# Four edge passes of a graph network: edges in tiles across partitions, or in runs along them

## The chip, the cores and the metric

The kernel runs on one core of one Trainium2 chip. The time is the device time of one execution in microseconds, taken over three runs; a profile of one more execution shows every instruction.

## The reference

Four graph layers run over the same 6250 nodes of 64 features and the same 206,250 edges, sorted by target. After each layer the result is added to the node's features and normalised over the 64 features. With `src` and `dst` the ends of an edge:

- Layer 0: `agg[v] = sum of x[src] * rsqrt(out_deg[src] * in_deg[dst])` over the edges into v, then two linear layers with an exact gelu between.
- Layer 1: each edge has one of 8 types, which picks the weights of `z = x W[type]`; `e = relu(a_s . z[src] + a_d . z[dst])`, a softmax of e over the edges into v, and the sum of z[src] with those weights.
- Layer 2: the plain sum of x[src] over the edges into v, plus (1 + eps) x, then two linear layers with a relu between.
- Layer 3: the softmax form again, with 4 heads of 16 features, a leaky relu, and a term of its own for each edge, worked out from a 206,250 x 64 array.

So each layer is an edge pass (fetch a row for every edge, weight it, sum by target), and layers 0 and 2 are followed by a node layer that works on the 49 blocks of 128 nodes.

## The kernel before

**Layout.** The edge list is cut into T = 1612 tiles of 128 consecutive edges, one edge per partition. GpSimd fetches the 128 source rows of a tile with one indirect DMA (L924 in the passes of layers 0 and 2, L1159 in those of layers 1 and 3). Targets are sorted, so a tile falls into one block of 128 nodes, or two; each pair of tile and block is a visit, 1660 in all.

**Sums.** VectorE compares each tile's targets with the node numbers (L953, L1208) and gets a 128 x 128 matrix of zeros and ones. TensorE multiplies it with the fetched rows and adds into PSUM, which holds all 49 blocks (`add_visit`, L685). Which tile and which block a visit has comes from tables that setup works out and TensorE's queue loads into registers.

**The order of work in layers 0 and 2** (`gather_sum`): the index lists of 16 tiles are copied by ScalarE into one of four slots (`tiles`, L891 to L897), once the visits that used the slot are summed; GpSimd waits for the copy and issues 16 gathers. In layer 2 VectorE also works out the edge term of layer 3 between its compares (L767, L772), from pieces of the edge array that SyncE loads and stores.

**The order of work in layers 1 and 3** (`attend`): groups of 48 tiles in two buffers. For each group TensorE turns the scores, VectorE adds the target's part, takes running maxima by scans forward and backward, ScalarE takes exponentials, VectorE scales the sums so far, multiplies the rows (L1297) and makes the compares, and TensorE makes the visits. ScalarE copies the next index list (L1126) when the products of the group are made. The target's part of each edge's score is worked out before (`target_rows`, L1741 to L1750): the node layer scatters each node's values to the place where its run of edges starts, and scans carry them on along the run.

**Setup** (L258 to L652): the degree of each source is counted by one-hot matmuls (L460, L611): VectorE compares low and high parts of the number with a list, 26 columns at a time, TensorE multiplies. Between the shares of the count it makes the tables of the visits, transposes the edge lists and flags, and GpSimd already fetches 64 tiles for layer 0 (L396), whose scaling by degree is done later (`early_rates`).

**Node layers** (`node_layer`): seven groups of seven blocks; the sums are taken from SBUF (L1794, L1871), and GpSimd scatters 49 small blocks (L1517).

## Time and profile before

| | us |
|---|---|
| median of three runs | 10852.44 (10848.1 to 10892.52) |
| profiled execution, its own time | 10854.47 |
| profiled execution, its span | 10852.5 |

| engine | busy, us | share of the span |
|---|---|---|
| TensorE, matmuls | 3661.5 | 34% |
| TensorE, weight loads | 3422.7 | 32% |
| VectorE | 3264.6 | 30% |
| ScalarE | 230.0 | 2% |
| GpSimd | 6357.3 | 59% |

The span goes from the first instruction to the last; the execution's own time also holds what lies around them. Busy time counts an engine's instructions without its waits, and without the time between two instructions of a queue, which the trace calls "issue" where nothing that it shows was waited for. The shares are averages over seven stages. In the rows, `rows` is the buffer of fetched rows of layers 0 and 1, `rows_l` and `rows_a` those of layers 2 and 3.

### The profile page before, as it was taken

How to read it: one execution, taken by the hardware profiler on the slowest of the kernel's cores; microseconds unless marked ns; L12 is line 12 of the kernel's file. 1: busy time of each engine (PE TensorE's matmuls, PEld its weight loads, DVE VectorE, ACT ScalarE, POOL GpSimd, SP SyncE). 2: the span in 40 equal slices, each digit the busy share in tenths (PEclk: the TensorE clock that was granted, in tenths of full speed). 3: DMA queues.
4: the chain of work that ended last, by engine and by line, in shares of the span. 5: the costliest groups of instructions: out<-in, count | busy, mean ns of one | idle time of the engine just before them, and what ended most of it. 6: DMA issues, size and time to landing. Idle time of an engine off the chain costs nothing. (4 is left out here: it accounts for less than half of the span.)

```text
span 10852.5 us, 57806 instructions
## 1 busy us (share of the span) xinstructions
PE 3661.5 (34%) x16690; PEld 3422.7 (32%) x16690; DVE 3264.6 (30%) x3849; ACT 230.0 (2%) x792; POOL 6357.3 (59%) x6584
## 2 busy tenths in 40 slices
PE   7333333335122233333423333333512222333333
PEld 6333333334122223332313333333412222233333
DVE  7110101103321122212224454454522222332323
ACT  1000000002000000000000000000000000000000
POOL 6566666664655566665466666666464444666552
PEclk6555555555555555555555555555555555555555
DMA  3311111112111111111011111121121101111110
GB/s 58 61 23 23 23 23 23 23 23 72 39 19 19 19 23 23 22 22 20 15 52 47 46 51 48 48 52 47 32 51 21 20 20 22 28 26 28 25 26 18
DMA packets 333038, 347.73 MB, mean 32 GB/s; under 512 B 181431, under 2 KB 210563, under 8 KB 326053
## 3 DMA queue, kind: packets, MB, share of 16 engines
q0 software_dynamic: 209952, 220.30, 10.8%
q1 hardware_dynamic: 122879, 124.48, 4.0%
q8 instruction: 153, 2.51, 0.1%
q14 instruction: 54, 0.44, 0.0%
HBM read 304.50 MB, written 40.66 MB: 32 GB/s over the span
## 5 line engine op out<-in xcount | busy, mean ns | idle before, releaser
L1159 POOL DMA_INDIRECT rows_a<-table,idx_c_a x1612 | 1542.7, 957 | 1264.7 <-ACT idx_c_a L1126 783.0
L1159 POOL DMA_INDIRECT rows<-table,idx_c_a x1612 | 1549.2, 961 | 1123.4 <-ACT idx_c_a L1126 641.3
L685 PE MATMUL acc_a<-msg_a,hot_a 128*128 x6640 | 1552.8, 415 | 1632.9 <-issue 1433.7
L924 POOL DMA_INDIRECT rows_l<-table,idx_c_l x1612 | 1528.7, 948 | 880.2 <-issue 490.0
L685 PEld LDWEIGHTS acc_a<-msg_a,hot_a 128*128 128x128 f32 x6640 | 1480.6, 327 | 1692.4 <-issue 1692.1
L924 POOL DMA_INDIRECT rows<-table,idx_c_l x1548 | 1465.6, 947 | 798.9 <-issue 467.5
L953 DVE TENSOR_TENSOR hot_l<-side_l,neg_tl 128x2048 f32<-128x2048 f32 x208 | 471.3, 2283 | 3127.2 <-remote 3009.5
L685 PE MATMUL acc_l<-rows_l,hot_l 128*128 x3320 | 766.3, 386 | 1579.8 <-issue 1516.1
L685 PEld LDWEIGHTS acc_l<-rows_l,hot_l 128*128 128x128 f32 x3320 | 766.7, 322 | 1580.1 <-issue 1579.8
L685 PE MATMUL acc_l<-rows,hot_l 128*128 x3320 | 768.4, 389 | 1417.8 <-issue 1397.1
L685 PEld LDWEIGHTS acc_l<-rows,hot_l 128*128 128x128 f32 x3320 | 764.9, 322 | 1422.1 <-issue 1422.0
L1285 DVE TENSOR_SCALAR acc_a<-acc_a,scale_a x165 | 32.0, 247 | 2061.5 <-PE acc_a L685 1829.7
L1255 DVE TENSOR_TENSOR score_a<-work_a,target_c_a 48x256 f32<-48x256 f32 (+2 forms) x102 | 38.0, 372 | 1607.8 <-DMA start_d<-start_i 765.7
L1208 DVE TENSOR_TENSOR hot_a<-work_a,neg_tl 128x2048 f32<-128x2048 f32 x208 | 462.0, 2275 | 2.5 <-remote 2.4
L772 DVE TENSOR_REDUCE part<-prod_e 125x132 f32<-125x8448 f32 x50 | 447.6, 8953 | 1.7
L767 DVE TENSOR_TENSOR prod_e<-feat,side_l 125x8448 f32<-125x8448 f32 x50 | 447.2, 8944 | 0.1
L1383 PE MATMUL work_a<-ident,tail_a 48*1 48x48 f32 (+3 forms) x136 | 32.0, 236 | 893.7 <-DVE tail_a L1231 675.4
L1383 PEld LDWEIGHTS work_a<-ident,tail_a 48*1 48x1 f32 (+3 forms) x136 | 10.5, 77 | 932.5 <-DVE tail_a L1231 704.2
L1378 PE MATMUL work_a<-ident,rows_a 128*48 128x128 f32 (+1 forms) x136 | 43.1, 411 | 701.0 <-DVE score_a L1255 463.3
L1378 PEld LDWEIGHTS work_a<-ident,rows_a 128*48 128x48 f32 (+1 forms) x136 | 14.9, 147 | 726.0 <-DVE score_a L1255 479.7
L1517 POOL DMA_INDIRECT spread<-node,runstart x98 | 100.8, 1028 | 224.4 <-ACT stage L1791 109.0
L611 PE MATMUL deg_ps<-hi_hot,lo_hot 128*128 128x49 bf16 x1612 | 159.1, 271 | 41.7 <-DVE hi_hot L460 40.9
(292 smaller groups left out, 2570.7 us busy)
## 6 DMA issues: line engine op xcount, KB each, us to landing
feat<-edge_attr SPq DMA_DIRECT2D x50, 1031.2 KB
rows<-table,idx_c_a POOLq DMA_INDIRECT x1612
rows_l<-table,idx_c_l POOLq DMA_INDIRECT x1612
rows_a<-table,idx_c_a POOLq DMA_INDIRECT x1612
rows<-table,idx_c_l POOLq DMA_INDIRECT x1548
table<-stage SPq DMA_DIRECT2D x49, 260.0 KB
spread<-zero SPq DMA_DIRECT2D x12, 832.0 KB
hot_a<-spread SPq DMA_DIRECT2D x2, 3328.0 KB
```

Of the source, the lines that this page charges most:

```text
L611: last = nc.tensor.matmul(deg_ps[:], lo_hot[:, s, :, k], hi_hot[:, s, :, k], start=False, stop=True, skip_group_check=True)
L685: return nc.tensor.matmul(acc[:, bass.ds(at, row.shape[-1])], hot, row, start=False, stop=True, skip_group_check=True)
L767: nc.vector.tensor_tensor(prod[0:EQ], feat[0:EQ, n].rearrange("p (c f) -> p c f", f=D).unsqueeze(2).broadcast_to([EQ, EH, H, D]), ve[0:EQ] ...
L772: nc.vector.reduce_sum(part[0:EQ, n].rearrange("p (c h) -> p c h", h=H), prod[0:EQ], AX).then_inc(scored, 1)
L924: pool.indirect_dma_start(rows[:, half * BODY + s * CH + k, 0:D], None, table, bass.IndirectOffsetOnAxis(idx_c[:, s, k:k + 1], 0))\
L953: nc.vector.tensor_tensor(hot[:, s * CH:s * CH + n], away.unsqueeze(1).broadcast_to([P, n, P]), along(neg_tl[:, bass.ds(c * CH, n)], P), A ...
L1159: pool.indirect_dma_start(rows[:, u, k, 0:row], None, table, bass.IndirectOffsetOnAxis(idx_c[:, u, k:k + 1], 0)).then_inc(gathered[u], 16)
L1208: nc.vector.tensor_tensor(hot[:, u * S + k:u * S + k + size], away.unsqueeze(1).broadcast_to([P, size, P]), along(neg_tl[:, g * S + k:g * ...
L1255: nc.vector.tensor_tensor(score[0:n, hs], work[0:n, 0:SHARE * P].rearrange("p (h c) -> p h c", h=SHARE), target_c[0:n, u, hs], ALU.add)\
L1378: last = nc.tensor.transpose(work[0:n, h % SHARE * P:(h % SHARE + 1) * P], rows[:, u, 0:n, score_at + h], ident[:])
L1383: nc.tensor.transpose(work[0:heads, 0:n], tail[0:n], ident[0:n, 0:n]).then_inc(tails_done, 1)
L1517: pool.indirect_dma_start(edges, bass.IndirectOffsetOnAxis(runstart[0:k, b:b + 1], 0), node[0:k, b, :], None)\
```

## The change

Edges now lie along the free dimension: partition p holds 1612 consecutive edges, and the passes go through 62 chunks of 26 columns. A gather of 128 rows fetches column k of a chunk for all partitions, so the number of gathers stays at 1612 a pass. The sum of a run of edges is a running sum along the partition that starts anew where the target changes: one scan for a chunk and all features, `state = keep * state + message`, in which `keep` is 0 at a run's start and 1 inside (in the attention passes the factor by which the maximum rose). `keep` lies in PSUM. The scanned rows are stored to memory; where a run ends, the row is the target's sum. Runs that cross partitions are mended at the end of a pass: a short scan over the 128 partitions' tails, and one fetch and one write back of the row at which each partition's first run ends. Then 49 indirect DMAs fetch the run-end rows of all nodes, in the node layer or at the attention pass's end.

Gone are the visit tables, the compares, the visit matmuls, the groups of 48 with their transposes and loads, the backward scans, the early gathers and their rates. Setup counts the sources as before. The targets are counted beside the first pass, two columns to a matmul. The target's part of the scores stays in SBUF instead of going through memory. The core of the diff:

```diff
-CH = 16
+CH = 26
+CHUNKS = T // CH
 SLOTS = 4
+TURNS = CHUNKS // SLOTS
...
+        def pair_hots(c, lows, highs, signal):
+            s = c % HSLOTS
+            nc.vector.tensor_tensor(lo_hot[:, s], iota_h[:], lows.unsqueeze(1).broadcast_to([P, P, CH]), ALU.is_equal).then_inc(signal, 1)
+            nc.vector.tensor_tensor(by_pair(hi_hot[:, s]), iota_h[:, 0:NB, 0:2].unsqueeze(1).broadcast_to([P, CH // 2, NB, 2]),
+                                    highs.rearrange("p (j k) -> p j k", k=2).unsqueeze(2).broadcast_to([P, CH // 2, NB, 2]), ALU.is_equal)\
+                .then_inc(signal, 1)
+        def count_pairs(c, pair_ps, signal):
+            s = c % HSLOTS
+            pair = by_pair(hi_hot[:, s])
+            for k in range(0, CH, 2):
+                last = nc.tensor.matmul(pair_ps, pair[:, k // 2].rearrange("p n k -> p (n k)"), lo_hot[:, s, :, k:k + 2], ...)
...
+        def lists(act, idx_c, idx, taken, chunk_ready, c):
+            s = c % SLOTS
+            if c >= SLOTS:
+                act.wait_ge(taken, c - SLOTS + 1)
+            nc.scalar.copy(idx_c[:, s], idx[:, c * CH:(c + 1) * CH]).then_inc(chunk_ready, 1)
...
+                pool.wait_ge(chunk_ready, want)
+                for k in range(CH):
+                    pool.indirect_dma_start(rows[:, s * CH + k, 0:row], None, table, bass.IndirectOffsetOnAxis(idx_c[:, s, k:k + 1], 0))\
+                        .then_inc(gathered[s], 16)
```

`gather_sum`, layers 0 and 2, for chunk c (ScalarE, then SyncE, VectorE and the end on GpSimd):

```diff
+                            if c:
+                                act.wait_ge(scanned, c)
+                            nc.scalar.copy(keeps[:, :, 1:1 + CH], same16[:, c * CH:(c + 1) * CH].unsqueeze(1).broadcast_to([P, D, CH]))\
+                                .then_inc(keeps_ready, 1)
+                            if c:
+                                nc.scalar.copy(msg[:, u, :, 0:1], msg[:, 1 - u, :, CH:1 + CH]).then_inc(carried, 1)
+                                keep_back(c - 1)
...
+                            act.wait_ge(gathered[s], 16 * CH * (c // SLOTS + 1))
...
+                            nc.scalar.copy(msg[:, u, :, 1:1 + CH], rows[:, s * CH:(s + 1) * CH, :].rearrange("p k f -> p f k")).then_inc(taken, 1)
+                            if c + SLOTS < CHUNKS:
+                                lists(act, idx_c, src_i, taken, chunk_ready, c + SLOTS)
...
+                            sp.wait_ge(back_ready, c + 1)
+                            sp.dma_start(places[:, c * CH:(c + 1) * CH, :], back[:, u]).then_inc(stored[u], 16)
+                            if more and 0 <= c - SLOTS < 2 * PIECES:
+                                more.sync(sp, c - SLOTS)
...
+                            if first and c + HSLOTS < CHUNKS:
+                                dve.wait_ge(counted, c + 1)
+                                hots(c + HSLOTS)
...
+                            flat = msg[:, u].rearrange("p f k -> p (f k)")
+                            nc.vector.tensor_tensor_scan(flat, keeps[:].rearrange("p f k -> p (f k)"), flat, 0.0, ALU.mult, ALU.add)\
+                                .then_inc(scanned, 1)
+                            if more and 0 <= c - SLOTS < 2 * PIECES:
+                                more.vector(dve, c - SLOTS)
...
+                            pool.wait_ge(stored[u], 16 * (CHUNKS // 2))
+                        pool.indirect_dma_start(fix[:], None, prefix0, bass.IndirectOffsetOnAxis(first_end[:, 0:1], 0)).then_inc(fix_in, 16)
+                        pool.wait_ge(fix_ready, 1)
+                        pool.indirect_dma_start(prefix0, bass.IndirectOffsetOnAxis(first_end[:, 0:1], 0), fix[:], None).then_inc(fix_out, 16)
```

`keep_back` is a ScalarE copy of the scanned chunk into the order of memory, `back`. `attend`, layers 1 and 3, for chunk c (VectorE; ScalarE copies the fetched scores before, takes `prob` and `fall` from `diff` as exponentials, and spreads `fall` over the features into `keeps`):

```diff
+                            link(nc.vector.tensor_tensor(score, score, target[:, :, here], ALU.add))
...
+                            for h in range(heads):
+                                last = nc.vector.tensor_tensor_scan(best_ps[:, h, 1:1 + CH], mneg16[:, here], score[:, h], best_ps[:, h, 0:1], ALU.add, ALU.max)
...
+                            link(nc.vector.tensor_copy(best[:, u], best_ps))
+                            link(nc.vector.tensor_tensor(diff[:, heads:2 * heads], best[:, u, :, 0:CH], best_ps[:, :, 1:1 + CH], ALU.subtract))
...
+                            nc.vector.tensor_tensor(diff[:, 0:heads], score, best[:, u, :, 1:1 + CH], ALU.subtract).then_inc(diff_ready, 1)
+                            dve.wait_ge(exp_ready, 2 * c + 1)
...
+                                nc.vector.tensor_tensor(msg[:, u, 0:D, 1:1 + CH], fetched[:, :, 0:D].rearrange("p k f -> p f k"), prob.broadcast_to([P, D, CH]),
+                                                        ALU.mult).then_inc(taken, 1)
...
+                            nc.vector.tensor_tensor_scan(flat, keeps[:].rearrange("p f k -> p (f k)"), flat, 0.0, ALU.mult, ALU.add)\
+                                .then_inc(scanned, 1)
...
+                        for b in range(NB):
+                            pool.indirect_dma_start(agg[:, b, 0:wide], None, prefix, bass.IndirectOffsetOnAxis(endrow[:, b:b + 1], 0))\
+                                .then_inc(sums_in[b // BPB], 16)
```

`score`, `best_ps`, `diff`, `prob` and `keeps` lie in PSUM, the rest in SBUF. The target's part (`target_rows`) is worked out ahead of the chunks, in 4 parts of 403 columns:

```diff
-                        sp.dma_start(starts, places[:, at, :]).then_inc(starts_in, 16)
...
-                            sp.dma_start(out_places[:, :, (k - 1) * W:k * W], part).then_inc(part_out, 16)
...
+                        sp.dma_start(starts[:], places[:, k * W:(k + 1) * W, :]).then_inc(starts_in, 16)
...
+                            into = starts[:, :, r] if by_relation else target[:, r, here]
+                            link(nc.vector.tensor_tensor_scan(into, inside[:, here], starts[:, :, r], first[:, r:r + 1], ALU.mult, ALU.add))
```

## Rows read from the trace of the kernel before

**Rows 1.** The profile's page: busy us (share of the span) and instructions of each engine.

```profile
PE 3661.5 (34%) x16690; PEld 3422.7 (32%) x16690; DVE 3264.6 (30%) x3849; ACT 230.0 (2%) x792; POOL 6357.3 (59%) x6584
```

**Rows 2.** Windows: length, each engine's busy time (instructions), TensorE clock, DMA.

```profile
0.00:247.70 247.70, 178.59 (x1848) 163.38 (x1848) 200.11 (x211) 27.56 (x24) 168.34 (x100) 0.68 0.33 49
247.70:2488.50 2240.80, 756.82 (x3254) 750.91 (x3255) 256.25 (x146) 19.08 (x94) 1465.60 (x1548) 0.50 0.14 29
2488.50:2667.90 179.40, 148.73 (x588) 111.19 (x589) 65.21 (x126) 66.36 (x188) 51.22 (x50) 0.53 0.24 78
2667.90:5340.30 2672.40, 807.32 (x3385) 737.81 (x3382) 608.00 (x1145) 24.10 (x97) 1549.17 (x1612) 0.50 0.13 24
5340.30:5450.50 110.20, 47.54 (x213) 44.95 (x214) 45.84 (x64) 5.98 (x12) 0.00 (x0) 0.50 0.08 15
5450.50:7749.20 2298.70, 725.06 (x3125) 724.09 (x3124) 1090.31 (x207) 19.76 (x97) 1528.74 (x1612) 0.50 0.19 49
7749.20:7923.40 174.20, 115.30 (x486) 96.62 (x486) 99.38 (x121) 26.62 (x175) 51.53 (x50) 0.51 0.15 13
7923.40:10730.80 2807.40, 831.64 (x3568) 745.73 (x3566) 843.87 (x1743) 34.73 (x97) 1542.73 (x1612) 0.50 0.13 27
10730.80:10852.50 121.70, 50.54 (x230) 48.05 (x230) 55.67 (x86) 5.78 (x8) 0.00 (x0) 0.50 0.07 14
```

**Rows 3.** Timeline, third pass: start, duration, instruction [idle time before it].

```profile
6112.31 8.94 DVE L767 TENSOR_TENSOR prod_e<-feat,side_l 125x8448 f32<-125x8448 f32 x1
6112.75 0.94 POOL L924 DMA_INDIRECT rows_l<-table,idx_c_l  x1 [0.30 <-issue]
```

**Rows 4.** Groups by line and shape: busy us, mean ns | idle before, by releaser.

```profile
L924 POOL DMA_INDIRECT rows_l<-table,idx_c_l x1612 | 1528.7, 948 | 880.2 <-issue 490.0 <-ACT idx_c_l L897 390.2
L1159 POOL DMA_INDIRECT rows<-table,idx_c_a x1612 | 1549.2, 961 | 1123.4 <-ACT idx_c_a L1126 641.3 <-issue 482.0
L1159 POOL DMA_INDIRECT rows_a<-table,idx_c_a x1612 | 1542.7, 957 | 1264.7 <-ACT idx_c_a L1126 783.0 <-issue 481.7
L685 PE MATMUL acc_l<-rows_l,hot_l 128*128 x3320 | 766.3, 386 | 1579.8 <-issue 1516.1 <-DMA rows_l<-table,idx_c_l 48.0 <-DVE hot_l L953 15.4
L685 PEld LDWEIGHTS acc_l<-rows_l,hot_l 128*128 128x128 f32 x3320 | 766.7, 322 | 1580.1 <-issue 1579.8
```

**Rows 5.** Timeline: ScalarE's cast, setup's last compare, first node layer's first sum.

```profile
18.85 1.53 ACT L570 CAST hi<-src_h 128x1612 bf16<-128x1612 int32 x1
...
231.34 0.82 DVE L460 TENSOR_TENSOR hi_hot<-iota_h,hi 128x1274 bf16<-128x1274 bf16 x1
...
2542.53 0.63 DVE L1794 TENSOR_TENSOR h_l<-agg,in_scale 128x448 f32<-128x448 f32 x1
```

**Rows 6.** Timeline, start of the second pass, VectorE and GpSimd.

```profile
2681.70 1.87 POOL L1159 DMA_INDIRECT rows<-table,idx_c_a  x1 [0.30 <-issue]
2682.86 0.15 DVE L1742 COPY first_l<-hot_a 128x1 f32<-128x1 f32 x1
2683.05 1.95 DVE L1741 TENSOR_TENSOR_SCAN hot_a<-inside,first_l,hot_a 128x832 f32<-128x832 bf16 x1
2683.88 1.87 POOL L1159 DMA_INDIRECT rows<-table,idx_c_a  x1 [0.30 <-issue]
```

**Rows 7.** VectorE groups by line and shape, as in rows 4.

```profile
L772 DVE TENSOR_REDUCE part<-prod_e 125x132 f32<-125x8448 f32 x50 | 447.6, 8953 | 1.7
L460 DVE TENSOR_TENSOR lo_hot<-iota_h,lo 128x3328 bf16<-128x3328 bf16 x62 | 117.2, 1891 | 13.6 <-PE deg_ps L611 9.3 <-ACT hi L570 3.0 <-DVE first_dst L538 0.3
L1297 DVE TENSOR_TENSOR msg_a<-rows_a,work_a 128x1088 f32<-128x1088 f32 x100 | 122.8, 1282 | 4.5 <-PE work_a L1392 1.1
L1259 DVE TENSOR_TENSOR score_a<-score_a,edge_c_a 48x512 f32<-48x512 f32 x33 | 34.9, 1058 | 1.1
L1741 DVE TENSOR_TENSOR_SCAN hot_a<-inside,first_l,hot_a 128x832 f32<-128x832 bf16 x16 | 31.2, 1952 | 27.4 <-DMA target_d<-msg_a 14.6 <-DMA et_s_l<-et_d 12.4
```

**Rows 8.** DMA issues: queue, count, KB each, median us to landing.

```profile
table<-agg SPq DMA_DIRECT2D x1, 800.0 KB, 7.0
```

More of the change, by code:

```diff
@@ L73 @@
 D = 64
-EARLY_ROWS = -(-KE * P // (T - 1))
 R = 8
@@ L652, in _ @@
-                    count(3)
+                    pe.wait_ge(zero_ready, 1)
+                    nc.tensor.matmul(deg_ps[:], zeros16[:], zeros16[:, 0:NB], start=True, stop=True, skip_group_check=True)
+                    for c in range(CHUNKS):
+                        pe.wait_ge(hot_ready, 2 * (c + 1))
+                        count_hots(c, deg_ps[:], counted)
         serial = itertools.count()
@@ L663, in held @@
             return engine.snap(register)
-        def steps(body):
-            for i in range(ITERS):
-                body(i, CH if i < ITERS - 1 else CH - (V - VU))
-        TOP = (NG - 1) * BANK + (BPB - 1) * AW
-        BOUNDED = "the table is worked out from a block number clamped to 0..NB - 1"
-        def zero_sums(acc, summed):
-            for b in range(NG):
-                last = nc.tensor.matmul(acc[:, b * BANK:(b + 1) * BANK], zeros16[:, 0:P], zeros16[:], start=True, stop=True,
-                                        skip_group_check=True)
-            last.then_inc(summed, 1)
@@ L912, in _, with keep_back @@
-                        act.wait_ge(summed, 1 + VCHUNKS)
-                        keep_sums(nc.scalar.copy, acc, kept, range(NG - SUMS_BY_ACT, NG))
+                        def keep_back(c):
+                            u = c % 2
+                            if c >= 2:
+                                act.wait_ge(stored[u], 16 * (c // 2))
+                            nc.scalar.copy(back[:, u].rearrange("p k f -> p f k"), msg[:, u, :, 1:1 + CH]).then_inc(back_ready, 1)
+                        for c in range(SLOTS):
+                            lists(act, idx_c, src_i, taken, chunk_ready, c)
@@ new lines, in attend @@
+                msg = tsb(f"msg_{tag}", [P, 2, sums, 1 + CH])
+                keeps = tps(f"keeps_{tag}", [P, sums, 1 + CH])
+                back = tsb(f"back_{tag}", [P, 2, CH, wide])
+                warm = tsb(f"warm_{tag}", [P, 1])
+                first_part = before_first(tsb, target)
+                into_m = tsb(f"into_m_{tag}", [heads, P])
+                best_m = tsb(f"best_m_{tag}", [heads, P])
+                factor = tsb(f"factor_{tag}", [heads, 2, P])
+                factor_f = tsb(f"factor_f_{tag}", [sums, 2, P])
@@ new lines, in attend @@
+                carry_ps = work(sums)
+                carry_m_ps = work(heads)
+                score = work(heads * CH).rearrange("p (h k) -> p h k", h=heads)
+                best_ps = work(heads * (1 + CH)).rearrange("p (h k) -> p h k", h=heads)
+                diff = work(2 * heads * CH).rearrange("p (h k) -> p h k", h=2 * heads)
+                chunk_ready = sem(f"chunk_ready_{tag}")
+                gathered = [sem(f"gathered_{tag}_{s}") for s in range(SLOTS)]
+                one = sem(f"one_{tag}")
@@ L1162, in _ @@
-                        first_part.pool(pool)
-                        groups(pool, body)
+                        first_part.pool(pool)
+                        gathers(pool, rows, row, idx_c, table, gathered, chunk_ready, one)
+                        for u in range(2):
+                            pool.wait_ge(stored[u], 16 * (CHUNKS // 2))
+                        pool.indirect_dma_start(fix[:], None, prefix, bass.IndirectOffsetOnAxis(first_end[:, 0:1], 0)).then_inc(fix_in, 16)
+                        pool.wait_ge(fix_ready, 1)
```

1533 lines of the change are left out of this document (559 added, 974 removed).

## The prediction, made before the change was run

> **What bounds the kernel now.** I read the page's busy times first. No engine is near full: GpSimd is the busiest at 59%, TensorE's matmuls have 34%, and each share averages stages with different limits [rows 1]. So the span is cut at the first and last gather of each edge pass [rows 2]: the four passes take 2240.8, 2672.4, 2298.7 and 2807.4 us, 10,019.3 of 10,852.5; the five stretches around them take 833.2. What is worth anything is worth it inside the passes.
>
> In a pass GpSimd issues one indirect DMA for each 128 edges. Undisturbed, one takes 0.94 us with 0.30 before the next [rows 3]. The third pass's group says it in total: 1528.7 us busy and 490.0 of "issue" for 1612 gathers, 2018.7 us or 1.25 each; the other 390.2 of idle time ended with ScalarE's copy of the next index list [rows 4]. That copy waits until the slot is summed, so TensorE sets the pace: 3320 loads at 322 ns and 3320 matmuls at 386 ns, one behind the other, are 2351 us, against 2353 for the pass with a tail of 54 us, as the first pass has it [rows 2, 4, 5]. In the two attention passes GpSimd issues the same way (1549.2 + 482.0 and 1542.7 + 481.7) but waits 641.3 and 783.0 us for lists, because scores, running maxima, exponentials, products and 128 x 128 matmuls of 48 tiles hand over to each other. **Beneath every pass lies a floor of about 2020 us of gathers**, and the change keeps all 4 x 1612 of them.
>
> **The passes after.** The one-hot compares, the visit matmuls and the waits on them go. 62 chunks of 26 gathers take their place, at 26 x 1.25 = 32.5 us of GpSimd time each. The question is whether the work on a chunk fits under that. Prices: a scan 1952/832 = 2.35 ns an element, a product with one operand in PSUM 1282/1088 = 1.18, a ScalarE copy 1.53 us for 1612 elements = 0.95, a small instruction 0.15 us, with 104 elements 0.3 [rows 5 to 7].
> - First pass: scan of 64 x 27 = 1728 elements 4.1 us; three ScalarE copies of 1664 elements 4.7 and three small ones 0.7; they form a ring of about 9.5 us. VectorE also does the moved target compares, 3328 + 1274 elements. In setup they cost 1.89 + 0.82 us with both operands as bf16 in SBUF; with one in PSUM I take 1.18 ns, 5.4 us, as the nearest row of that kind (the bound below is 2.7). TensorE's 13 matmuls fill otherwise idle time. VectorE: 10 of 32.5 us.
> - Third pass: the scan and one edge-score piece, 8.94 + 8.95 us [rows 3, 7]: 22 us. SyncE has the prefix store ahead of each piece's load and store; a piece is ready 18 us after the scan, so the next store, 32 us on, doesn't wait behind it. In every pass SyncE's stores add 845 KB to a chunk, 26 GB/s, to passes that now move 24 to 49 GB/s at DMA shares of 0.13 to 0.19 [rows 2]; I count no loss for that.
> - Attention, one head: ScalarE 2.4 us (copy back, carry, score), nine small VectorE steps 2.1, exponentials 0.6, product of 1690 elements 2.0 (beside ScalarE's 1.6 for the factors), scan of 65 x 27 4.1: a ring of 11 us. Four heads: 104 elements in each small step and four small scans: 13.5.
>
> The copies and products now read or write with steps of 256 bytes and more. The nearest row is an add with one operand in steps of 16 bytes: 1058/512 = 2.07 ns an element against 1.18. Taking 0.9 ns more for each of the three transposing instructions adds 4.5 us: 18 at most. The Trainium skill ("Advanced Engine Details and Errata", section "SBUF Cachelines") says that accesses which each touch a new 16-byte line pay a penalty; it speaks against this layout, and the trace agrees (2.07 against 1.18). By it a ring would be 18 us, by the contiguous rows 13.5; the sum is the same, as both lie under 32.5. If that cover went, each us above 32.5 would cost 62 us a pass.
>
> Whether the gathers keep 1.25 us beside so much VectorE work is what decides. While scans with both operands in SBUF run back to back, a gather takes 1.87 us and starts every 2.18, one per scan [rows 6]. Beside an 8.94 us product with one operand in PSUM it takes 0.94 [rows 3]. All steady instructions of the new loops have one operand in PSUM, but no scan of that kind is in the trace. Bounds: no loss, or the whole scan lost to the gathers (4.1 us in each chunk). I take none, since the second operand's place is what sets [rows 3] apart from [rows 6]. The Trainium skill ("SBUF — State Buffer", "Who interferes with whom") says that a VectorE instruction with two SBUF inputs contends with a GpSimd one that reads SBUF, and one with a single SBUF input outside the 2-port modes doesn't. By it the loss is none; if [rows 6] held for any scan, the sum would be rival A's.
>
> So the passes cost what their own gathers cost: 2019 (third pass's rate) + 10 for the two-SBUF mask instructions at the start of the first; 2031 + 5 in the second, where target rows, 4 parts of about 23 us compute and 8 us load (3.3 MB took at most 12.4 [rows 7]), end at 126 us, just when the four slots (104 gathers, 130 us) run out; 2019; 2024. **Sum 8108, against 10,019.3.**
>
> **Around the passes.**
> - Setup: 62 pairs of compares (2.71 us, as now) remain, while tile tables, transposes and 77 indirect DMAs go. Now the casts end at 20.4 and 15.5 us pass from the last compare to the first gather [rows 5]; the sources load first after the change, so I take 17 (14 to 20.4): 17 + 168 + 15.5 = 201 instead of 247.7.
> - Tails of passes 1 and 3: now 54 us, TensorE's lag. After: landing 3, copy 1.6, scan 4.1, copy 1.6, store 7 (800 KB landed in 7.0 [rows 8]), then GpSimd's fetch of each partition's first run-end row and its write back, 4 each. About 25. The node layer then waits for 7 of GpSimd's 49 new gathers, 8.8 + 3 us; the rest run at 8.8 us a group ahead of it, and its scatters, queued behind all 49 (61 us), still end with the last group. So 179.4 - 54 + 25 + 12 = 162, and 174.2 becomes 157.
> - Tails of the attention passes: last chunk 14, landing 3, store 7, fix 10, 49 gathers 61 + 3, last norm group 5.4, store 7: 110, plus 10 where two-SBUF norm instructions hold gathers, plus 7 for the barrier: 127 each, instead of 110.2 and 121.7. The landings of 3 us are estimates between 0 and the 7.0 of [rows 8].
>
> Rest 201 + 162 + 127 + 157 + 127 = 774. **Span 8108 + 774 = 8882**; the profiled execution took 2 us more than its span (10,854.47), and stands 0.02% above the median of 10,852.44, so no correction: **8885 us**, 18% less. The low end takes landings and holds at nothing: 8790.
>
> **Rivals.**
> A. The scans hold off gathers although a factor lies in PSUM, or the compares do. For: [rows 6]. Against: [rows 3]. Compares alone 62 x 5.4 = 335, so 9220; scans 62 x 16.5 over four passes = 1020, so 9900.
> B. A ring outgrows 32.5 us in the attention passes, through transposing copies or handovers. It needs three times my count; at 40 us in both, 2 x 62 x 7.5 = 930, so 9815; in one, 9350.
> C. Slower: every VectorE instruction takes the gathers' turn. Chunks hold 10 + 22 + 8 + 9.4 us in the four passes, 2840 us in all (edge pieces in 50 chunks), so 11,725. It is slower than before once over 0.7 of that time is lost (1970 us). Against: [rows 3], where the gathers don't notice an instruction of 9 us.
> D. The change doesn't do what it says: the lists come late for a reason other than the sums. Then passes keep 10,019 and only setup and tails move: 10,019 + 774 + 2 = 10,795.
>
> **Chances.** Forecast 0.78, A 0.09 (a third of it compares alone), B 0.06, C 0.03, D 0.04. The range 8790 to 9250 holds the forecast and A's first case, 0.81. Faster by over 0.5% (54 us, about what a measurement of this kernel can tell): all but C and half of D, 0.95; same 0.02; slower 0.03.
>
> **What would show it.** GpSimd's gathers at 0.95 + 0.30 in all passes, almost no idle time ended by index copies, GpSimd about nine tenths taken, its issue time counted; scans of 4 us; rings of 9 to 18 us with VectorE and ScalarE idle until a gather lands; first gather near 201. Gathers of 1.5 us or more beside scans would mean A or C; index copies ending long idle times, B or D.

## The result and the profile after

The changed kernel takes **9772.67 us** (median of 8 runs, 9769.64 to 9774.41) where the kernel before takes 10854.3 beside it: a ratio of 0.8994 (95% interval 0.8978 to 0.901). The forecast was 8885, with a range up to 9250. The gain has the sign that was forecast and 55% of its size: 888 us are missing. The profiled execution took 9774.75 us, its span is 9773.0.

The page of the kernel after, busy times and the groups of the new chunk work:

```profile
PE 529.6 (5%) x3103; PEld 405.4 (4%) x3103; DVE 3377.0 (35%) x2878; ACT 1842.3 (19%) x1989; POOL 7086.9 (73%) x6764
...
L465 POOL DMA_INDIRECT rows_l<-table,idx_c_l x3224 | 3397.7, 1054 | 1313.7 <-issue 1066.6
L465 POOL DMA_INDIRECT rows_a<-table,idx_c_a x3224 | 3384.1, 1050 | 1070.7 <-issue 1070.7
L696 DVE TENSOR_TENSOR_SCAN msg_l<-keeps_l,msg_l 128x1728 f32<-128x1728 f32 x124 | 465.8, 3756 | 2723.7 <-issue 2027.8
...
L578 ACT COPY msg_l<-rows_l 128x1664 f32<-128x1664 f32 x124 | 371.7, 2998 | 3033.2 <-DMA rows_l<-table,idx_c_l 3033.2
```

Against [rows 1, 4]: within a pass no gather waits for an index list any more (the attention passes' idle time is all "issue"; the 247 us that `rows_l` has beside it lie ahead of the first gathers of passes 1 and 3), and ScalarE waits 3033 us for rows, as forecast. But a gather now takes 1.05 us on average, not 0.948. Windows by stretch, cut at the first and last gather of each pass, columns as in [rows 2]:

```profile
0.00:223.20 223.20, 158.92 (x1613) 147.49 (x1613) 168.31 (x143) 9.30 (x10) 1.64 (x12) 1.00 0.10 26
223.20:2459.40 2236.20, 195.77 (x816) 139.74 (x816) 582.39 (x356) 486.28 (x304) 1736.59 (x1612) 0.58 0.18 52
2459.40:2665.20 205.80, 98.66 (x380) 62.64 (x380) 57.67 (x116) 69.28 (x187) 100.83 (x101) 0.55 0.25 79
2665.20:4890.60 2225.40, 0.00 (x0) 0.00 (x0) 615.35 (x794) 357.58 (x486) 1676.29 (x1612) 0.50 0.21 51
4890.60:5007.70 117.10, 2.53 (x6) 0.92 (x6) 49.59 (x117) 9.83 (x22) 50.41 (x51) 0.50 0.16 36
5007.70:7236.10 2228.40, 0.00 (x0) 0.00 (x0) 1129.61 (x171) 485.92 (x303) 1661.13 (x1612) 0.50 0.25 73
7236.10:7434.80 198.70, 71.20 (x282) 53.69 (x282) 58.41 (x117) 30.06 (x175) 100.06 (x101) 0.50 0.16 24
7434.80:9663.80 2229.00, 0.00 (x0) 0.00 (x0) 663.17 (x947) 384.75 (x486) 1707.76 (x1612) 0.50 0.21 56
9663.80:9773.00 109.20, 2.49 (x6) 0.88 (x6) 52.47 (x118) 9.33 (x17) 52.23 (x51) 0.50 0.18 41
```

| | forecast | measured | difference |
|---|---|---|---|
| four passes | 8108 | 8919.0 | +811 |
| setup | 201 | 223.2 | +22 |
| after passes 1 and 3 (node layers) | 162, 157 | 205.8, 198.7 | +44, +42 |
| after passes 2 and 4 (attention) | 127, 127 | 117.1, 109.2 | -10, -18 |

What the reader is to see first: the four passes differ by a factor of two in VectorE's busy time (582 to 1130 us) and take the same 2225 to 2236. Whatever adds 200 us to each does not depend on the chunk's work. Windows of 196 us, the gathers alone (busy time, count, clock, DMA share, GB/s): the first of a pass's start, the others from later in each pass.

```profile
255.00:451.00 196.00, 148.12 (x157) 1.00 0.20 57
989.00:1185.00 196.00, 153.01 (x142) 0.51 0.17 45
3800.00:3996.00 196.00, 147.50 (x140) 0.50 0.19 46
6000.00:6196.00 196.00, 145.59 (x140) 0.50 0.26 75
8500.00:8696.00 196.00, 150.28 (x140) 0.50 0.20 51
```

157 gathers in 196 us are 1.25 us each, the forecast's price. 140 are **1.40 us**. The timeline shows both within the first pass: an early chunk, then a late one.

```profile
396.25 0.94 POOL L465 DMA_INDIRECT rows_l<-table,idx_c_l  x1 [0.30 <-issue]
...
396.73 3.76 DVE L696 TENSOR_TENSOR_SCAN msg_l<-keeps_l,msg_l 128x1728 f32<-128x1728 f32 x1 [23.20 <-ACT msg_l L578]
397.50 0.95 POOL L465 DMA_INDIRECT rows_l<-table,idx_c_l  x1 [0.30 <-issue]
398.75 0.94 POOL L465 DMA_INDIRECT rows_l<-table,idx_c_l  x1 [0.30 <-issue]
...
400.83 3.62 DVE L226 TENSOR_TENSOR lo_hot<-iota_h,halves_ps 128x3328 bf16<-128x3328 bf16 x1
401.24 0.94 POOL L465 DMA_INDIRECT rows_l<-table,idx_c_l  x1 [0.30 <-issue]
```

```profile
1341.01 1.79 POOL L465 DMA_INDIRECT rows_l<-table,idx_c_l  x1 [0.30 <-issue]
...
1343.10 1.09 POOL L465 DMA_INDIRECT rows_l<-table,idx_c_l  x1 [0.30 <-issue]
...
1344.50 1.10 POOL L465 DMA_INDIRECT rows_l<-table,idx_c_l  x1 [0.30 <-issue]
...
1347.30 0.94 POOL L465 DMA_INDIRECT rows_l<-table,idx_c_l  x1 [0.31 <-issue]
...
1359.92 1.78 POOL L465 DMA_INDIRECT rows_l<-table,idx_c_l  x1 [0.30 <-issue]
```

Early, scan and compare run over gathers that don't notice them: 0.94. Late, runs of gathers take 1.09 or 1.79 and then 0.94 again, and some of the long ones stand where no other engine works (the last line: between 1347.3 and 1368.4 the timeline has nothing but gathers and the last chunk's store). Call the time from one chunk's first gather to the next chunk's its period. The first one to four chunks of a pass take 33 to 39 us; then it is 32.45 us for six chunks, and from some chunk between the 8th and the 11th on it is 36.4 on average (26 x 1.40).

### The profile page after: what moved, and what is told of

The parts are those of the page before. It is cut to its first block and busy times, and to the rows that moved or that the text cites. A ratio compares the mean times of both kernels' runs of the same rounds, so it can differ in the third digit from the quotient of the medians.

```text
span 9773.0 us, 20035 instructions
## 1 busy us (share of the span) xinstructions
PE 529.6 (5%) x3103; PEld 405.4 (4%) x3103; DVE 3377.0 (35%) x2878; ACT 1842.3 (19%) x1989; POOL 7086.9 (73%) x6764
## 5 line engine op out<-in xcount | busy, mean ns | idle before, releaser
L465 POOL DMA_INDIRECT rows_l<-table,idx_c_l x3224 | 3397.7, 1054 | 1313.7 <-issue 1066.6
L465 POOL DMA_INDIRECT rows_a<-table,idx_c_a x3224 | 3384.1, 1050 | 1070.7 <-issue 1070.7
L696 DVE TENSOR_TENSOR_SCAN msg_l<-keeps_l,msg_l 128x1728 f32<-128x1728 f32 x124 | 465.8, 3756 | 2723.7 <-issue 2027.8
L578 ACT COPY msg_l<-rows_l 128x1664 f32<-128x1664 f32 x124 | 371.7, 2998 | 3033.2 <-DMA rows_l<-table,idx_c_l 3033.2
L960 DVE TENSOR_TENSOR_SCAN msg_a<-keeps_a,msg_a 128x1755 f32<-128x1755 f32 (+1 forms) x124 | 483.2, 3897 | 11.4
L841 ACT COPY back_a<-msg_a 128x1690 f32<-128x1690 f32 (+1 forms) x124 | 416.4, 3358 | 0.0
L556 ACT COPY back_l<-msg_l 128x1664 f32<-128x1664 f32 x124 | 377.4, 3044 | 7.8 <-DVE msg_l L696 7.8
L226 DVE TENSOR_TENSOR lo_hot<-iota_h,halves_ps 128x3328 bf16<-128x3328 bf16 x62 | 224.5, 3621 | 2.1
L950 DVE TENSOR_TENSOR msg_a<-rows_a,prob_ps_a 128x1768 f32<-128x1768 f32 x62 | 206.9, 3336 | 19.1 <-issue 14.5
L855 ACT COPY keeps_a<-fall_a 128x1690 f32<-128x1690 f32 (+1 forms) x124 | 199.0, 1605 | 3.9
```

The source lines that it names most:

```text
L226: nc.vector.tensor_tensor(lo_hot[:, s], iota_h[:], lows.unsqueeze(1).broadcast_to([P, P, CH]), ALU.is_equal).then_inc(signal, 1)
L465: pool.indirect_dma_start(rows[:, s * CH + k, 0:row], None, table, bass.IndirectOffsetOnAxis(idx_c[:, s, k:k + 1], 0))\
L556: nc.scalar.copy(back[:, u].rearrange("p k f -> p f k"), msg[:, u, :, 1:1 + CH]).then_inc(back_ready, 1)
L578: nc.scalar.copy(msg[:, u, :, 1:1 + CH], rows[:, s * CH:(s + 1) * CH, :].rearrange("p k f -> p f k")).then_inc(taken, 1)
L696: nc.vector.tensor_tensor_scan(flat, keeps[:].rearrange("p f k -> p (f k)"), flat, 0.0, ALU.mult, ALU.add)\
L841: nc.scalar.copy(back[:, u, :, 0:sums].rearrange("p k f -> p f k"), msg[:, u, :, 1:1 + CH]).then_inc(back_ready, 1)
```

## The experiments

**1 to 4: is it the stores, the engines' work, or the loop?** The first edit stores one row of 26 (and fetches run ends from the short table), the second cuts each chunk's copies, products and scans to one feature, the third writes GpSimd's loop out, the fourth is the first two together. Sums are left out in 1, 2 and 4.

```diff
-sp.dma_start(places[:, c * CH:(c + 1) * CH, :], back[:, u])
+sp.dma_start(places[:, c:c + 1, :], back[:, u, CH - 1:CH])
...
-nc.scalar.copy(msg[:, u, :, 1:1 + CH], rows[:, s * CH:(s + 1) * CH, :].rearrange("p k f -> p f k"))
+nc.scalar.copy(msg[:, u, 0:1, 1:1 + CH], rows[:, s * CH:(s + 1) * CH, :].rearrange("p k f -> p f k")[:, 0:1])
...
-            with pool.Fori(1, TURNS) as i:
+            for i in range(1, TURNS):
```

> The changed kernel with each chunk's store of prefix rows cut to one row of 26 on each partition (32 to 36 KB instead of 845 to 936 KB, as many transfers); the end rows are fetched from that short table, so the sums are left out. In the changed kernel a gather holds GpSimd 0.944 us in the first 6 to 9 chunks of a pass and 1.05 to 1.09 us on average from there on, in every pass. Theory S (the stores hold the gathers up): gathers stay at 0.944 + 0.305 us to the end of each pass, four passes shorter by some 210 us each, time about 8,920. Theory E (the work of VectorE and ScalarE in each chunk does it): nothing changes but the last store, time 9,720 to 9,780. Theory L (GpSimd's own loop, or the long unrolled programs of the others): 9,720 to 9,780.

> The changed kernel with the stores in full size, but every large instruction of a chunk (ScalarE's factors and the two transposing copies, VectorE's product and running sum) cut to one feature of 64 to 68, so that the sums are left out; the number of instructions and all waits stay. Compares of the first pass and edge pieces of the third stay too. Theory S: the gathers get long as before after the first chunks, 9,700 to 9,780. Theory E: gathers at 1.25 us in the second and fourth pass and perhaps in the others, 8,900 to 9,100. Theory L: 9,700 to 9,780.

> The changed kernel with GpSimd's loop over 15 turns written out, so that all 1612 gathers of a pass are straight code; nothing is left out. Theory L in its first form (the loop of 104 gathers): gathers at 1.25 us throughout, about 8,920, or a different pattern of long ones. Theories S and E: 9,770 within 30, long gathers at the same places of a chunk.

> Both cuts together: stores of one row of 26 and instructions of one feature of 64 to 68; sums left out. Theories S and E: gathers at 0.944 + 0.305 us in all passes but for the compares, 8,850 to 8,950. Theory L (nothing but GpSimd's gathers, its loop and the programs' length matter): the gathers still get long after 6 to 9 chunks, 9,600 to 9,780.

Measured: 9778.19, 9794.63, 9776.54, 9797.38. Nothing moved: from first to last gather the four passes add up to 8918 to 8920 us in each, and to 8918 in the kernel after. The gathers of the fourth, early and late:

```profile
246.00:346.00 100.00, 75.70 (x80) 0.58 0.24 77
1000.00:1196.00 196.00, 150.54 (x141) 0.52 0.11 24
3800.00:3996.00 196.00, 148.12 (x142) 0.50 0.13 25
```

With 24 GB/s instead of 45 the late rate is the same 141 in 196 us. In the first pass VectorE still has the target compares (28 of the 196 us busy instead of 52); in the second (the third line) it is busy for 12 us, and the rate is the same. Stores, the engines' large instructions and the loop are out.

**5: a pause.** Each chunk's gathers wait until the chunk before is taken.

```diff
+                if want > 1:
+                    pool.wait_ge(taken, want - 1)
```

> The loop written out as in the run before, and ahead of every chunk GpSimd waits until the chunk before it was taken out of the row buffer: a pause of about 4.2 us in the first and third pass, 7 us in the second, 9 us in the fourth, by the changed kernel's timeline; nothing is left out. In all of the last four runs each chunk of 26 gathers took 36.4 us (1.40 us a gather) after the first 7 to 10 chunks, and 32.5 us (1.25) before. Theory P (gathers can be kept up at one in 1.40 us only, and a pass begins with a credit of some 20 to 30 us): the pause is paid out of the same time, so no gather is longer than 0.95 us, a chunk takes 36.7 us in the first and third pass, 39.5 in the second and 41.5 in the fourth, 10,250 to 10,400 in all. Theory F (something in each chunk, with a fixed place in it, takes 3.9 us): the pause comes on top, chunks of 41, 43 and 45 us, 11,200 to 11,400.

Measured 10,648.92. GpSimd's group of this kernel, by line (the last entries are what ended its idle time):

```profile
L467 POOL DMA_INDIRECT rows_l<-table,idx_c_l x3224 | 3051.9, 947 | 1824.6 <-issue 944.7 <-ACT idx_c_l L456 848.3 <-ACT msg_l L580 31.6
```

The mean is back at 947 ns (945 in the attention passes): not one run of long gathers is left in four passes. The pauses came out longer than assumed (periods 37.4, 40.2, 37.4 and 42.0 us, all above 36.4), and the second pass's first chunk took 118 us, as its rows are taken only once the target rows are worked out: hence the time above the expectation. What it shows: a pause is not added to 36.4 but paid out of it. The surplus over 0.94 is a debt that is collected, not a slower instruction.

**6, 7, 13: what is counted?** Gathers of 64 rows, gathers that all read rows 0 to 127, gathers of 8 rows. Most edges, or all true sources, are left out.

```diff
-pool.indirect_dma_start(rows[:, s * CH + k, 0:row], None, table, bass.IndirectOffsetOnAxis(idx_c[:, s, k:k + 1], 0))
+pool.indirect_dma_start(rows[0:P // 2, s * CH + k, 0:row], None, table, bass.IndirectOffsetOnAxis(idx_c[0:P // 2, s, k:k + 1], 0))
...
+pool.indirect_dma_start(rows[0:8, s * CH + k, 0:row], None, table, bass.IndirectOffsetOnAxis(idx_c[0:8, s, k:k + 1], 0))
...
-nc.scalar.copy(idx_c[:, s], idx[:, c * CH:(c + 1) * CH]).then_inc(chunk_ready, 1)
+nc.scalar.copy(idx_c[:, s], own[:, 0:1].broadcast_to([P, CH])).then_inc(chunk_ready, 1)
```

> The changed kernel with gathers of 64 rows (partitions 0 to 63) instead of 128, the other rows set to zero once, so the sums of half of the edges are left out; as many gathers as before. Theory P in the form that the limit is one of descriptors (rows): a gather in 0.70 us could be kept up, so GpSimd's own time for a gather of half the rows sets the pace and no gather gets longer later in a pass; below 8,500. Theory P in the form that it is one of gathers: 1.40 us for each after the first 200, whatever the rows, if GpSimd's own time is shorter; 9,700 to 9,800.

> The changed kernel with the index lists filled with the partition's number, so each gather fetches the same 128 neighbouring rows of the table; the sums are not the reference's. If the reads of scattered rows in HBM set 1.40 us: gathers at 1.25 throughout, some 8,920. If not (theory P with a limit in the issue): 9,750 to 9,800, long gathers from the same chunks on.

> The changed kernel with gathers of 8 rows (partitions 0 to 7) instead of 128, the other rows set to zero once, so the sums of all but 8 x 1612 edges are left out; as many gathers as before. With 64 rows a gather took GpSimd 0.90 us and the long run stayed at 1.40 us a gather. If the limit counts transfers whatever they carry: 36.4 us a chunk again, 9,760 to 9,810. If it is set by the pieces that each of the 16 queues of a transfer gets, as soon as there are any: with 8 rows at most half of them get one, so a chunk takes what GpSimd itself needs, 30 to 31 us, and the whole 8,250 to 8,450.

Measured 9808.34, 9781.09, 9829.49. Gathers of 8 rows, early and late:

```profile
246.00:346.00 100.00, 73.81 (x87) 0.55 0.20 74
1000.00:1196.00 196.00, 149.95 (x141) 0.52 0.07 23
```

They start faster (87 in 100 us, against 80) and fall to the same 141 sooner. The four passes take 8922, 8921 and 8924 us in numbers 6, 7 and 13; what 6 and 13 lose beside that lies around the passes, where VectorE first sets the row buffers to zero. Neither rows, bytes nor the places they come from are counted, but gathers, or something of which each gather has the same number.

**8, 9, 10, 15: instruction supply and descriptor space.** One wait ahead of each gather; 8 and 24 KiB of descriptor space instead of 16; two waits ahead of each gather.

```diff
+                    pool.wait_ge(one, 1)
+                    pool.wait_ge(chunk_ready, 1)
...
-    nc = bacc.Bacc("TRN2", target_bir_lowering=False, num_devices=1)
+    nc = bacc.Bacc("TRN2", target_bir_lowering=False, num_devices=1, dynamic_dma_scratch_size=8192)
...
+    nc = bacc.Bacc("TRN2", target_bir_lowering=False, num_devices=1, dynamic_dma_scratch_size=24576)
```

> The changed kernel with one more instruction of GpSimd's queue ahead of every gather: a wait on a semaphore that has been up since the start of the pass; nothing is left out. So far: 1.40 us a gather in the long run, whatever the stores, the other engines' work, the loop, the rows fetched and their number (64 or 128). If the limit is the supply of GpSimd's instructions, twice as many make it worse: beyond 1.40 us a gather, 10,000 or more. If it lies behind the gather (its transfers or what they leave to be cleared up), the wait costs its own few hundredths of a us out of the 0.15 to spare: chunks of 36.4 us, 9,750 to 9,800.

> The changed kernel with the part of SBUF set aside for GpSimd's transfer descriptors cut from 16 KiB to 8 KiB a partition; nothing is left out. If the credit at the start of a pass (some 28 us, 185 to 210 gathers) is this space filling up, faster than it is given back at one gather in 1.40 us, half the space gives half the credit: long gathers after about 95 gathers, each pass 12 to 15 us longer, 9,815 to 9,840; the long-run 36.4 us a chunk stays. If the space has nothing to do with it: 9,760 to 9,790, long gathers from the same chunk on.

> The same space raised to 24 KiB a partition; nothing is left out. If the credit is this space: long gathers only after about 280 gathers, each pass 12 to 15 us shorter, 9,710 to 9,730. If it has nothing to do with it: 9,760 to 9,790.

> The changed kernel with two waits (on semaphores that are long up) ahead of every gather, since a single one was folded into the gather's own instruction (20,035 instructions as in the changed kernel); two can't both be, so GpSimd's queue holds one instruction more for each gather; nothing is left out. If GpSimd's instructions can be supplied only at one in 0.7 or 1.4 us: chunks of 45 us and more, 11,500 and up. If the limit lies elsewhere: 36.4 us a chunk, 9,770 to 9,830.

Measured 9772.95, 9771.78, 9773.45, 9828.4. The space does nothing. Number 8 says nothing: its single wait became part of the gather's own instruction (20,035 instructions, as in the kernel after). In number 15 the waits are instructions of their own (6720 instead of 272), and the time rises by 0.6% only; GpSimd's timeline there:

```profile
1062.72 0.94 POOL L467 DMA_INDIRECT rows_l<-table,idx_c_l  x1 [0.47 <-issue]
...
1069.01 0.94 POOL L467 DMA_INDIRECT rows_l<-table,idx_c_l  x1 [1.15 <-issue]
```

The same 0.15 and 0.85 us that made gathers of 1.09 and 1.79 now stand ahead of the gather, which stays at 0.94. So the hold falls on what GpSimd has next in its queue; the gather isn't slower in itself. The waits aren't quite free: periods now swing between 32.4 and 43.4 us around 36.3, and the four passes take 77 us more.

**11: the factors in SBUF.** The change's own choice undone.

```diff
-                keeps = tps(f"keeps_{tag}", [P, D, 1 + CH])
+                keeps = tsb(f"keeps_{tag}", [P, D, 1 + CH])
```

> The changed kernel with the scan's factors in SBUF instead of PSUM, in all four passes; nothing is left out. The prediction's step on this: a scan with both operands in SBUF holds the gathers up, one with a factor in PSUM doesn't (no gather of the first six chunks is longer than 0.95 us in the changed kernel). If that step is right, a gather that meets the scan of 3.8 to 4 us gets long in the first chunks already, by 2 to 4 us in each chunk. And by theory P (1.40 us a gather in the long run, pauses are paid out of it) this costs next to nothing in the end: 9,770 to 9,850. If holds come on top of the 36.4 us a chunk: 10,300 to 10,700. If the place of the factor doesn't matter: first chunks as in the changed kernel, 9,773.

Measured **9703.45** in one run, 69 us faster than with factors in PSUM, which nobody expected (number 16, which keeps this edit, has four runs). The timeline early in the first pass:

```profile
372.65 3.76 DVE L696 TENSOR_TENSOR_SCAN msg_l<-keeps_l,msg_l 128x1728 f32<-128x1728 f32 x1 [26.23 <-ACT msg_l L578]
373.32 3.84 POOL L465 DMA_INDIRECT rows_l<-table,idx_c_l  x1 [0.30 <-issue]
```

The gather beside the scan takes 3.84 us and ends 0.75 us behind it. The Trainium skill ("SBUF — State Buffer", "Who interferes with whom") says that a VectorE instruction with two SBUF inputs contends with a GpSimd instruction that reads SBUF, and one with a single SBUF input outside the 2-port modes doesn't; 3.84 here and 0.94 in the kernel after agree. The hold costs 2.9 us a chunk (period 35.4), but it is paid out of the same 36.4. Passes 1 and 4 slow to 36.4 only at chunk 26. Passes 2 and 3 never do (35.65 and 35.35 to the end): a fixed rate alone doesn't explain it. They are 10 and 36 us shorter, 47 of the 69; another 14 lie in the stretch behind the second pass (103 us instead of 117).

**14: a short pause.** Each chunk waits for its predecessor's rows to land, about 2 us.

```diff
+                if want > 1:
+                    pool.wait_ge(gathered[(want - 2) % SLOTS], 16 * CH * ((want - 2) // SLOTS + 1))
```

> The loop written out, and ahead of each chunk GpSimd waits until its own chunk before has landed: a pause of some 1.2 us a chunk (ScalarE takes a chunk 1.45 us after its last gather) instead of 5.0 and more; nothing is left out. Two readings are left of what the runs showed. Fixed rate: 36.4 us for 26 gathers, whatever stands between; then the pause is absorbed, long gathers come a little later, chunks stay at 36.4 and the time at 9,770 to 9,800. Reset: the run with the factors in SBUF held one gather by 2.9 to 3.2 us in each chunk and kept 35.4 and 35.7 us a chunk to the end of two passes, which a fixed rate and a credit of 28 us don't allow (64 and 43 us would be needed); if a short stop clears what builds up, chunks of 33.5 to 34 us without long gathers, four passes of 2,090, 9,150 to 9,250 in all.

Measured 9792.62: the pause is absorbed whole (four passes of 8926 us in all, against 8918). Periods in the first pass, for chunks 3, 5, 7, 9, 12, 15 and 26 and the mean of the last 31, worked out from the traces:

```
chunk             3    5    7    9   12   15   26   last 31
after          32.5 32.5 32.4 36.1 36.7 36.4 36.4   36.40
8 rows         30.3 32.7 36.5 36.2 36.6 36.5 36.5   36.45
short pause    34.3 34.4 34.4 34.4 34.4 36.4 36.4   36.40
factor in SBUF 35.4 35.4 35.4 35.4 35.4 35.4 36.4   36.40
pause          37.4 37.5 37.5 37.3 37.5 37.3 37.4   37.44
```

The faster a chunk, the sooner the limit. Summed from the second chunk to the limit, what was gained on 36.4 is 23.7, 22.1, 23.8 and 24.0 us in the first four lines, and up to 32 in the other passes that reach the limit (with the first chunk, where it is faster than 36.4): **a rate of one gather in 1.40 us with an allowance of 22 to 32 us**, there again at each pass's start (16 to 19 in number 15, with its added instructions).

**12, 16: the late start.** The loads of `x` put behind those of targets and types; and number 11 with the three edge lists loaded as 112 and 15 partitions instead of 127. Absolute times in the expectations count from a zero some 11 us ahead of the profile's.

```diff
-                    sp.dma_start(xcur[:, 0:NB - 1, :], x[0:(NB - 1) * P, :].rearrange("(b p) f -> p b f", p=P)).then_inc(x_in, 16)
...
+                    sp.dma_start(xcur[:, 0:NB - 1, :], x[0:(NB - 1) * P, :].rearrange("(b p) f -> p b f", p=P)).then_inc(x_in, 16)
...
-                    sp.dma_start(src_i[0:P - 1, :], by_partition(src)).then_inc(src_in, 16)
+                    sp.dma_start(src_i[0:112, :], by_partition(src)[0:112]).then_inc(src_in, 16)
+                    sp.dma_start(src_i[112:P - 1, :], by_partition(src)[112:P - 1]).then_inc(src_in, 16)
```

> The changed kernel with the loads of the node features issued behind the loads of targets and types instead of between sources and targets; nothing is left out. In the changed kernel the casts of the source halves end at 53.9 us, where the prediction took 17, and the first gather starts at 234.3 instead of 201. If these loads, in pieces of 256 bytes, hold up the load of the sources ahead of them: casts end near 20, first gather near 200, time 9,735 to 9,745. If not: 9,770 to 9,775.

> The run with the factors in SBUF (9,703 us), and in it the loads of sources, targets and types split into 112 and 15 partitions instead of 127 at once; nothing is left out. In the changed kernel the records of the first 46 us show these loads moving one packet of 6,448 bytes at a time (0.243 us each, 127 of them 31 us). If 112 partitions go over 16 queues, the sources land some 25 us sooner, the first gather starts near 207 instead of 234, and the time is 9,675 to 9,682. If the load is one at a time for another reason: 9,700 to 9,706.

Measured: 9770.24, a ratio to the kernel before of 0.9004 (0.8989 to 0.9019), nothing; and **9694.68**, 0.8873 (0.8847 to 0.89). The first instruction that reads the sources, in the kernel after and then in number 16:

```profile
37.82 1.00 DVE L317 TENSOR_SCALAR part_i<-src_i 128x1612 int32<-128x1612 int32 x1 [36.12 <-DMA src_i<-src]
```

```profile
7.62 1.00 DVE L320 TENSOR_SCALAR part_i<-src_i 128x1612 int32<-128x1612 int32 x1 [5.92 <-DMA src_i<-src]
```

A list over 127 partitions moved one packet of 6448 bytes at a time, 0.243 us each, 127 of them 31 us. Split, it lands 30 us sooner, and the first gather starts at 193.0 instead of 223.3. The whole gained only 9 us on number 11, as its four passes were 17 us longer.

**17, 18: the node layers.** In the kernel after, TensorE's product and the ScalarE step that needs it alone, then a transpose and the VectorE copy that needs it, 22 to 44 us into the 49 gathers of summed rows:

```profile
2512.36 1.96 PE L1287 MATMUL g_ps_l<-h_t_l,wa_l 64*64 64x512 f32 x4
...
2518.52 1.09 PE L1263 MATMUL t_ps_l<-ident,h_l 128*128 128x128 f32 x4 [4.20 <-DVE h_l L1414]
...
2524.71 1.28 ACT L1233 ACTIVATE g_t_l<-g_ps_l,ba_l 64x512 f32<-64x512 f32 x2 [18.58 <-remote]
...
2534.50 0.69 DVE L1161 COPY h_t_l<-t_ps_l 128x512 f32<-128x512 f32 x1 [11.57 <-remote]
```

The product ends at 2514.3 and ScalarE is let go at 2524.7; the transpose ends at 2519.6 and VectorE is let go at 2534.5. "remote" means that no recorded instruction ended when the signal came. Number 17 holds the layer until all 49 gathers have landed; number 18 (on number 16) has GpSimd fetch a group's rows only after a step two groups back.

```diff
-                            dve.wait_ge(sums_in[g], 16 * BPB)
+                            for n in range(NG):
+                                dve.wait_ge(sums_in[n], 16 * BPB)
...
+                            if b % BPB == 0 and b // BPB >= 3:
+                                pool.wait_ge(gt_ready, 2 * (b // BPB - 1))
```

> The kernel after the change, but the node layer's first sum waits until all 49 gathers of summed rows have landed, so its products no longer run beside them. In the kernel after, the second stage's VectorE and ScalarE instructions start 10 to 19 us after the recorded end of TensorE's product that they wait for, all of it while the 49 gathers are issued. Theory T (TensorE's signals come late because GpSimd issues gathers back to back beside them): the first sum starts near 2553, the first node copy of ScalarE some 16 us later as in the kernel before, no step waits for a late signal, and the two stretches take 205 to 220 us each instead of 205.8 and 198.7: 9,780 to 9,810 in all. Rival U (the signals are late because TensorE has sat idle, or for the layer's own order of steps): the same 35 to 45 us are lost after the first sum, and the stretches take 245 or more: 9,850 or more.

> The kernel with factors in SBUF and split loads, and in the node layers GpSimd fetches the summed rows of a group of seven blocks (from the fourth group on) only once ScalarE has made the hidden rows of the group two before it. Theory T: signals are prompt again in the gaps, the first node copy comes 20 to 25 us after the first sum instead of 60, the groups follow every 14 us, and the two stretches take 160 to 175 us instead of 204 and 198: 9,610 to 9,650 in all. Rival U: the first copy still comes 50 us or more after the first sum, and the time is 9,685 or more.

Number 17 took 9797.0: theory T. Its first steps on ScalarE:

```profile
2556.20 1.94 PE L1288 MATMUL g_ps_l<-h_t_l,wa_l 64*64 64x512 f32 x4 [0.87 <-DVE h_t_l L1162]
...
2558.22 1.29 ACT L1234 ACTIVATE g_t_l<-g_ps_l,ba_l 64x512 f32<-64x512 f32 x2 [85.41 <-PE g_ps_l L1288]
```

0.08 us from product to activation, and the first node copy 21 us after the first sum instead of 60. Number 18 took 9681.21 (9645.37 to 9690.11), a ratio of 0.8901 (0.8865 to 0.8936), which the intervals don't tell from number 16. T's size missed there: the stretches are 202 and 196 us. Two steps of its first node layer:

```profile
2499.47 1.28 ACT L1238 ACTIVATE g_t_l<-g_ps_l,ba_l 64x512 f32<-64x512 f32 x2 [4.87 <-PE g_ps_l L1292]
```

```profile
2546.82 1.96 PE L1292 MATMUL g_ps_l<-h_t_l,wa_l 64*64 64x512 f32 x4
...
2562.79 1.28 ACT L1238 ACTIVATE g_t_l<-g_ps_l,ba_l 64x512 f32<-64x512 f32 x2 [17.12 <-remote]
```

In the gaps the signals are prompt and the first copy comes 34 us after the first sum. Then the 21 or more scatters that had piled up behind the last fetches go out back to back, the signals are 10 to 20 us late again, and the fourth group's copies start 38 us after the third's. The delay moved with the burst: it belongs to indirect DMAs issued back to back. Neither cure gained much: waiting makes the two stretches 221 and 207 us instead of 206 and 199, and pacing 202 and 196 instead of number 16's 204 and 198.

## Why the prediction was right or wrong

- **The step that failed: "the passes cost what their own gathers cost", 1612 x 1.25 = 2019.** The price of one gather was right (0.94 + 0.30, in the first chunks with everything else at work). What was wrong was to take it for a rate that lasts. Its source, [rows 4], is gathers in groups of 16 with waits of 390 us between them: the passes of before took 2240.8 to 2807.4 us [rows 2], 1.43 us and more for each gather issued, so the kernel before never kept up 1.25 over a pass. The sustained 1.40 gives 62 x 36.4 = 2257 less the allowance, against 2225 to 2236 measured. That is 811 of the 888 us. The forecast's term for it, what the gathers lose beside the new work, was taken as none; it came out at some 200 us a pass, and that work isn't its cause.
- **"Whether the gathers keep 1.25 us beside so much VectorE work" was the wrong question with the right answer.** They don't notice scans and compares with an operand in PSUM (0.94), and they are held 2.9 us by a scan that has none (number 11). Rival B's 9815 us is nearest to the result in time, and rival A's 9900 next: by luck, as both are out by their mechanisms.
- **No loss from stores**: right (number 1).
- **Chunk work under 32.5 us**: right, in every pass, since no list was late. Scan 3.76 us for 4.1, compares 3.62 + 1.48 for 5.4. The copies with steps of 256 bytes take 3.0 us against 1.55 for ScalarE's cast of as many elements without, within the bound of 0.9 ns an element; with that agrees the rule of the Trainium skill ("Advanced Engine Details and Errata", "SBUF Cachelines") that accesses which each touch another 16-byte line pay a penalty. Rivals B, C and D are out: ScalarE waits for rows, not the gathers for chunk work, early gathers don't notice VectorE, and the lists come in time. Two slips in the working change nothing: 8882 and 2 make 8884, and a chunk's store is 832, 858 or 936 KB, not 845.
- **Setup**: the compares and the step behind them were priced rightly. The casts were due at 17 and end at 42.9: the load of the sources, taken to land sooner because it is first, moved packet after packet and let VectorE start on them at 37.8 only (number 16 gets there at 7.6). The way from the casts to the first gather took 180 us for 183.5.
- **Node-layer tails**: the first sum starts 41 us after the last gather, for 37 forecast, so the rows are in time. But the first node copy follows 60 us later instead of 21 (number 17): the forecast costed fetches that run ahead of the layer at nothing, and TensorE's signals are late beside them (numbers 17 and 18). **Attention tails**: 10 and 18 us shorter than forecast. The way from the last gather to the first fetch took 19 and 21 us where 24 were counted, and the 49 gathers 63 and 65 where 61 and 10 of holding were.

## What to carry to other kernels

A price read from bursts is not a rate: where a change takes away the waits between bursts, look in the trace for the longest stretch that ran without one, and count what that stretch did in all. When a stage takes the same time whatever the work beside it, and a pause put in costs nothing, a rate is being enforced somewhere. Then time saved on each item is worth nothing (gathers of 8 rows were quicker to issue, and the passes as long); fewer items should be worth their full price, which no run here tried.

## What the runs showed of the hardware

- Indirect DMAs from GpSimd settle at one in 1.40 us, for 8, 64 or 128 rows alike, after an allowance of 22 to 32 us.
- TensorE's signals come late while GpSimd issues them back to back, VectorE's and ScalarE's don't: 10 to 20 us in the node layers. The same lag shows in the first pass, where the trace has the times at which the target count's signal arrives. In number 11 it grows from 9.4 to 30.5 us over 20 chunks, and the period goes from 35.4 to 36.4 when it stops growing; in the kernel after it grows from 11.0 to 23.5 in three chunks and stays at 27.8 in the late ones. That is 1 and 4 us a chunk, 36.4 less the period each time; with number 5's pauses no recorded signal lags after the first chunks. So a backlog builds up from the pass's start, at what is gained on 1.40 us a gather, and GpSimd is held once it is full. That fits one queue for both; but 8.8 us after the first pass's last gather a signal of TensorE is prompt, sooner than a queue with 27.8 us in it would empty.
- **What stays open**: what is handed on once per gather at 1.40 us, and why passes 2 and 3 of number 11 stay at 35.65 and 35.35 us a chunk. The number of completion signals of a gather, the nearest suspect, wasn't tried, as each gather needs its own.
